# Per-token norm statistics held as one number per token, in four stages of a two-layer model

**Profiler page.** One profiled execution on the slowest core, in us unless ns is written; L12 is line 12 of the kernel. 1 busy time (PEld: TensorE's weight loads), 2 busy tenths in 40 slices (PEclk: granted clock), 3 DMA queues, 4 the chain that ended last, 5 costly groups with the idle time before them and its releaser, 6 DMA issues. The chain is left out here.

```text
span 4809.0 us, 192113 instructions
## 1 busy us (share of the span) xinstructions
PE 4210.8 (88%) x74016; PEld 3351.0 (70%) x74017; DVE 3900.8 (81%) x6510; ACT 3381.0 (70%) x5947; POOL 2752.5 (57%) x3197
## 2 busy tenths in 40 slices
PE   7898875697454799999999999999999999999996
PEld 4444432375231688888887888888887888788884
DVE  5777757643446899999999999989999999999996
ACT  4555521254223688978997898879987898889994
POOL 3222213634221777767776777767776777677771
PEclk9999977798776999999999999999999999999997
DMA  3000003252210211121111211121112111121110
GB/s 150 1 0 0 0 0 118 88 200 77 95 59 19 67 44 48 41 63 46 47 48 51 57 43 48 42 65 42 48 43 59 47 48 44 40 67 45 48 43 30
DMA packets 141883, 255.16 MB, mean 53 GB/s; under 512 B 34160, under 2 KB 56944, under 8 KB 137072
## 3 DMA queue, kind: packets, MB, share of 16 engines
q1 hardware_dynamic: 133520, 235.49, 16.7%
q0 software_dynamic: 8192, 17.84, 1.3%
HBM read 70.76 MB, written 44.04 MB: 24 GB/s over the span
## 5 line engine op out<-in xcount | busy, mean ns | idle before, releaser
L2522 POOL TENSOR_TENSOR d_rc<-d_rc,d_rs 128x512 f32<-128x512 f32 x768 | 963.6, 1276 | 473.4 <-DVE d_rs L2605 459.1
L2532 POOL TENSOR_TENSOR d_rc<-d_rc,d_inv 128x1024 f32<-128x1024 f32 x384 | 722.9, 1903 | 121.2 <-DVE d_inv L2626 120.9
L2088 PE MATMUL d_pair<-d_W_high,d_xs_high 128*128 128x512 f32 x1152 | 519.0, 451 | 122.4 <-DVE d_W_low L2591 42.5
L2605 DVE TENSOR_TENSOR d_rc<-d_pair,d_rot 128x512 f32<-128x512 f32 x768 | 528.1, 688 | 89.1 <-ACT d_sq L2337 72.6
L2337 ACT ACTIVATE d_sq<-d_pair 128x512 f32<-128x512 f32 x768 | 435.2, 597 | 139.0 <-PE d_pair L2088 133.9
L2605 DVE TENSOR_TENSOR d_rs<-d_pair,d_rot 128x512 f32<-128x512 f32 x768 | 523.0, 681 | 0.0
L2088 PE MATMUL d_pair<-d_W_low,d_xs_high 128*128 128x512 f32 x1152 | 461.0, 400 | 1.5 <-issue 1.5
L2088 PE MATMUL d_pair<-d_W_high,d_xs_low 128*128 128x512 f32 x1152 | 461.5, 401 | 0.4 <-issue 0.4
L2615 DVE TENSOR_REDUCE d_ss<-d_sq 128x16 f32<-128x1024 f32 x384 | 448.3, 1210 | 0.0
L2235 PE MATMUL d_pair<-d_OT,d_Wo 128*128 128x128 f32 x3072 | 383.6, 279 | 0.0
L2132 PE MATMUL d_pair<-d_ident,d_rc 128*128 128x128 f32 x3072 | 368.2, 273 | 1.0 <-ACT d_sq L2337 1.0
(11 more groups left out here) (370 smaller groups left out, 11146.5 us busy)
## 6 DMA issues: line engine op xcount, KB each, us to landing
d_VW<-d_V SPq DMA_DIRECT2D x768, 128.0 KB, 2.4
d_VW<-d_V SPq DMA_DIRECT2D x576, 64.0 KB, 2.0
leaf_rows<-a_zeros SPq DMA_DIRECT2D x12, 1152.0 KB, 14.7
q_xrow<-leaf_rows SPq DMA_DIRECT2D x24, 576.0 KB
leaf_out<-q_yrow SPq DMA_DIRECT2D x24, 512.0 KB
d_W_whole<-Wqkv_dram SPq DMA_DIRECT2D x7, 1536.0 KB, 6.7
f_xrow<-leaf_rows SPq DMA_DIRECT2D x8, 576.0 KB, 3.7
b_table<-q_w_dram SPq DMA_DIRECT2D x4, 1024.0 KB, 8.6
```

The lines of the kernel that those rows point to most:

```text
L2088: mm = nc.tensor.matmul(target, x_part[:, t.par, :], w_part[:, c, :], start=n == 0, stop=n == 2)
L2522: nc.gpsimd.tensor_tensor(own[:, :, a, :], own[:, :, a, :], other[:, :, 1 - a, :], ALU.add).then_inc(s[f"add{qk}_ready"], 1)
L2532: nc.gpsimd.tensor_tensor(heads(rc[:, t.par, half, :]), heads(rc[:, t.par, half, :]), inv[:, t.par, half, :].unsqueeze(2).to_broadcast([12 ...
L2605: ins = nc.vector.tensor_tensor(heads(target), heads(ps[:, j, :]), rot[:, t.par, half, cs, :].unsqueeze(1).to_broadcast([128, HP, DH]), AL ...
```

**Old kernel.**

| | us |
|---|---|
| time, median of 3 runs | 4807.64 (4807.0 to 4809.76) |
| the profiled execution, its span | 4809.0 |
| stage n: first n_xc starts, last b_XN product starts | 716.2, 755.6 |
| stage l: first l_r, last product | 1385.5, 1447.6 |
| stage c: first c_gates matmul, last product | 1452.2, 1544.9 |
| stage o: first o_r, last product | 4759.7, 4804.8 |
| one reciprocal of 128x512 on VectorE (median in n, l, c, o) | 3.346, 3.350, 3.344, 3.347 |
| one product of 128x512 on VectorE (the median in n, l and o) | 0.692 |

**Reference program.**

```python
def _layernorm(x, axis=-1):  # (x - mean) / sqrt(var + 1e-5)
    ...
x = L0_attn_x                                            # (16, 256, 128)
x = _layernorm(x + _L0_attn_ref(x, ...))                 # inside causal_attention
# _L0_ffn_ref begins with:  (stage n)
    mu = jnp.mean(x, -1, keepdims=True)
    sd = jnp.std(x, -1, ddof=1, keepdims=True)
    xn = (x - mu) / jnp.sqrt(sd + 1e-05)
    ...                                                  # tree-routed feed-forwards, attention
x = _layernorm(x + _L0_ffn_ref(x, ...))                  # stage l
# _L1_attn_ref:  (stage c, with the norm behind it)
    g = jnp.einsum('bsd,ed->bse', x, Wg) + bg            # v and d alike
    x_scan = jax.nn.sigmoid(g) * jnp.tanh(v)
    a = 0.001 + 0.998 * jax.nn.sigmoid(d)
    return _scan_causal(x_scan, a)                       # h = a_t * h + x_t
x = _layernorm(x + _L1_attn_ref(x, ...))
x = _layernorm(x + _L1_ffn_ref(x, ...))                  # six layers, then stage o
```

**Modification.** The variance is now made with the squares as the weights and one column of the constant matrix as the moving data, so that it comes out as one number per token (128 partitions x 4 columns for a batch). The root and the reciprocal are taken of 128x4. Four matmuls of the broadcast reciprocals with the identity then spread a batch to 128x512 in PSUM, where VectorE reads it. The loops of each stage put up to four batches in flight. In stage l the two additions are split: the one that doesn't need the gathered rows is made for all batches first. In stage o the addition goes from VectorE to GpSimd and the square from GpSimd to ScalarE. In the scan the gates have five PSUM banks and two SBUF buffers. The identity and the scan's weights and biases are loaded with the input.

```diff
@@ standardise @@
-                nc.tensor.matmul(ps[:, 2 + b % 2, :], var_w[:], xsq[:, b % 2, :], start=True, stop=True).then_inc(s["var_done"], 1)
+                for t in range(BTILES):                      # BTILES = 4
+                    mm = nc.tensor.matmul(ps_var[:, b % 2, t:t + 1], xsq[:, b % 3, 128 * t:128 * t + 128], var_w[:],
+                                          start=True, stop=True)
+                mm.then_inc(s["var_done"], 1)
...
+            def spread(b):
+                pe.wait_ge(s["inv_ready"], b + 1)
+                if b >= 2:
+                    pe.wait_ge(s["xn_ready"], b - 1)
+                for t in range(BTILES):
+                    mm = nc.tensor.matmul(ps_inv[:, b % 2, 128 * t:128 * t + 128], inv[:, b % 2, t:t + 1].to_broadcast([128, 128]),
+                                          ident[:], start=True, stop=True)
+                mm.then_inc(s["spread_done"], 1)
+
+            for i in range(NB + 3):
+                if i < NB:
+                    mean(i)
+                if 2 <= i < NB + 2:
+                    var(i - 2)
+                if i >= 3:
+                    spread(i - 3)
...
-                nc.vector.tensor_tensor(XN[:, BT * b:BT * b + BT], xc[:, b % 4, :], inv[:, b % 2, :], ALU.mult).then_inc(s["xn_ready"], 1)
...
+                nc.vector.tensor_tensor(XN[:, BT * b:BT * b + BT], xc[:, b % 4, :], ps_inv[:, b % 2, :], ALU.mult).then_inc(s["xn_ready"], 1)
@@ add_and_norm @@
+            for i in range(NB + 4):
+                if leaf is not None and i < NB:
+                    turned(i)
+                if 1 <= i < NB + 1:
+                    mean(i - 1)
+                if 3 <= i < NB + 3:
+                    var(i - 3)
+                if i >= 4:
+                    spread(i - 4)
...
+            for i in range(NB + 2):                          # ScalarE, in stages l and o
+                if i < NB:
+                    squared(i)
+                if i >= 2:
+                    deviation(i - 2)
...
+                    nc.gpsimd.tensor_tensor(flat(r[:, b % 3, :]), pair(b), flat(Y[:, BT * b:BT * b + BT]), ALU.add)\
+                        .then_inc(s["r_ready"], 1)           # GpSimd, in stage o
...
+            def presummed(b):                                # VectorE, in stage l, all 8 before the loop
+                part = flat(Y[:, BT * b:BT * b + BT])
+                nc.vector.tensor_tensor(part, part, pair(b), ALU.add).then_inc(s["presum"], 1)
@@ gated_scan @@
-        gate = sb("gate", [128, 3, BT])
+        gate = sb("gate", [128, 2, 3, BT])
...
+                    job = 3 * b + n
+                    if job >= GATE_BANKS:                    # GATE_BANKS = 5
+                        pe.wait_ge(s["gate_ready"], job - GATE_BANKS + 1)
+                    nc.tensor.matmul(ps[:, job % GATE_BANKS, :], W[:, n, :], pair(b), start=True, stop=True).then_inc(s["gates_done"], 1)
...
+            for i in range(NB + 4):
+                if i < NB:
+                    gates(i)
+                if 1 <= i < NB + 1:
+                    mean(i - 1)
+                if 3 <= i < NB + 3:
+                    var(i - 3)
+                if i >= 4:
+                    spread(i - 4)
...
+            for i in range(NB + 3):                          # ScalarE
+                if i < NB:
+                    gates(i)
+                if i >= 3:
+                    deviation(i - 3)
@@ build @@
+                sp.dma_start(ident[:], dram["ident"]).then_inc(s_const, 16)
+                sp.dma_start(C_W[:], dram["C_W"]).then_inc(s_const, 16)
+                sp.dma_start(C_bias[:], dram["C_bias"]).then_inc(s_const, 16)
                 sp.wait_ge(s_in, 16)
+                sp.wait_ge(s_const, 48)
```

More of the change, by code:

```diff
@@ L607, with standardise @@
 BT = BATCH * T
-LAG = 2
-def standardise(nc, dram, X, XN):
+BTILES = BT // 128
+def standardise(nc, dram, X, XN, ident):
     with ExitStack() as ctx:
@@ L617, in standardise @@
         mean_w = sb("mean_w", [128, 128])
-        var_w = sb("var_w", [128, 128])
+        var_w = sb("var_w", [128, 1])
         eps = sb("eps", [128, 1])
         xc = sb("xc", [128, 4, BT])
[L621 to L626, removed]
+        xsq = sb("xsq", [128, 3, BT])
+        sd = sb("sd", [128, 2, BTILES])
+        root = sb("root", [128, 2, BTILES])
+        inv = sb("inv", [128, 2, BTILES])
+        ps = ctx.enter_context(nc.psum_tensor("n_ps", [128, 2, 512], F32))
+        ps_var = ctx.enter_context(nc.psum_tensor("n_var", [128, 2, 512], F32))
+        ps_inv = ctx.enter_context(nc.psum_tensor("n_spread", [128, 2, 512], F32))
+        names = "memset_done mean_done xc_ready xsq_ready var_done sd_ready root_ready inv_ready spread_done xn_ready".split()
         s = {n: ctx.enter_context(nc.semaphore("n_" + n)) for n in names}
@@ L682, in centre, with inverse, scaled @@
                                         ps[:, b % 2, :].rearrange("p (s t) -> p s t", t=T), ALU.subtract).then_inc(s["xc_ready"], 1)
-            def scaled(b):
+            def inverse(b):
                 dve.wait_ge(s["root_ready"], b + 1)
                 if b >= 2:
-                    dve.wait_ge(s["xn_ready"], b - 1)
+                    dve.wait_ge(s["spread_done"], b - 1)
                 nc.vector.reciprocal(inv[:, b % 2, :], root[:, b % 2, :]).then_inc(s["inv_ready"], 1)
-                dve.wait_ge(s["inv_ready"], b + 1)
-                nc.vector.tensor_tensor(XN[:, BT * b:BT * b + BT], xc[:, b % 4, :], inv[:, b % 2, :], ALU.mult).then_inc(s["xn_ready"], 1)
[L692 to L696, removed]
+            def scaled(b):
+                dve.wait_ge(s["spread_done"], b + 1)
+                nc.vector.tensor_tensor(XN[:, BT * b:BT * b + BT], xc[:, b % 4, :], ps_inv[:, b % 2, :], ALU.mult).then_inc(s["xn_ready"], 1)
+            for i in range(NB + 3):
+                if i < NB:
+                    centre(i)
+                if 2 <= i < NB + 2:
+                    inverse(i - 2)
+                if i >= 3:
+                    scaled(i - 3)
 def routed_feed_forwards(nc, dram, src, modules, act_func, rows_dram, out_dram, scattered, gathered, bias_dram, table, pos):
@@ L1406, in add_and_norm @@
         xc = sb("xc", [128, 4, BT])
[L1407 to L1411, removed]
+        xsq = sb("xsq", [128, 3, BT])
+        std = sb("std", [128, 2, BTILES])
+        rstd = sb("rstd", [128, 2, BTILES])
+        ps = ctx.enter_context(nc.psum_tensor(f"{tag}_ps", [128, 2, 512], F32))
+        ps_var = ctx.enter_context(nc.psum_tensor(f"{tag}_var", [128, 2, 512], F32))
+        ps_rstd = ctx.enter_context(nc.psum_tensor(f"{tag}_spread", [128, 2, 512], F32))
+        names = "memset_done turned presum r_ready mean_done xc_ready xsq_ready var_done std_ready rstd_ready spread_done x_ready".split()
         s = {n: ctx.enter_context(nc.semaphore(f"{tag}_{n}")) for n in names}
@@ L1437, in _ @@
         def _(pe):
-            if leaf is not None:
-                pe.wait_ge(s["ident_in"], 16)
             pe.wait_ge(s["memset_done"], 2)
@@ L1444, in turned @@
                 if b >= 2:
-                    pe.wait_ge(s["added"], b - 1)
-                for t in range(4):
-                    mm = nc.tensor.transpose(ps_f[:, b % 2, 128 * t:128 * t + 128], F[:, 4 * b + t, :], ident[:])
+                    pe.wait_ge(s["r_ready"], b - 1)
+                for t in range(BTILES):
+                    mm = nc.tensor.transpose(ps_f[:, b % 2, 128 * t:128 * t + 128], F[:, BTILES * b + t, :], ident[:])
                 mm.then_inc(s["turned"], 1)
@@ L1459, in var, with spread @@
                     pe.wait_ge(s["std_ready"], b - 1)
[L1460 to L1475, removed]
+                for t in range(BTILES):
+                    mm = nc.tensor.matmul(ps_var[:, b % 2, t:t + 1], xsq[:, b % 3, 128 * t:128 * t + 128], mean_w[:, 0:1],
+                                          start=True, stop=True)
+                mm.then_inc(s["var_done"], 1)
+            def spread(b):
+                pe.wait_ge(s["rstd_ready"], b + 1)
+                if b >= 2:
+                    pe.wait_ge(s["x_ready"], b - 1)
+                for t in range(BTILES):
+                    mm = nc.tensor.matmul(ps_rstd[:, b % 2, 128 * t:128 * t + 128], rstd[:, b % 2, t:t + 1].to_broadcast([128, 128]),
+                                          ident[:], start=True, stop=True)
+                mm.then_inc(s["spread_done"], 1)
+            for i in range(NB + 4):
[7 more added lines that the diff above has]
+                    spread(i - 4)
         @block.scalar
@@ L1490, in deviation @@
                     act.wait_ge(s["rstd_ready"], b - 1)
[L1491 to L1498, removed]
+                nc.scalar.activation(std[:, b % 2, :], ps_var[:, b % 2, 0:BTILES], ACT.Sqrt, bias=eps[:, 0:1]).then_inc(s["std_ready"], 1)
+            for i in range(NB + 2):
[3 more added lines that the diff above has]
+                    deviation(i - 2)
         @block.gpsimd
@@ L1533, in centre, with inverse, scaled, fast_feedforward_block @@
```

(105 more changed lines are left out.)

102 lines of the change are left out of this document (44 added, 58 removed).

**Estimate beforehand.** Only the four norm stages, about 240 of 4807.64 us, were to move, TensorE replacing the reciprocal as limit. Gains of 3 (n), 7 (o), 23 plus 2 (c), 18 (l) gave about 53, leaned to 57: 4751 us, between 4731 and 4774.

**Outcome.** Run time went down by 1.7%.

| | before | changed |
|---|---|---|
| time, median | 4808.70 us (4807.0 to 4813.6, 4 runs) | 4721.88 us (4717.6 to 4729.9, 4 runs) |
| the profiled execution, its span | 4809.0 | 4728.0 |
| ratio | | 0.9825, 95% interval 0.9811 to 0.9839 |

What follows compares the result with a forecast made beforehand.

Steps and rivals of the forecast that it cites:

- the reciprocal: Norm stages: the 3.35 us full-tile reciprocal lies on the path, VectorE the limit in n and o; it all but vanishes.
- TensorE becomes the limit: After the change TensorE, no longer VectorE, limits n, o and c; VectorE needs only some 1.5 us per batch in n, o.
- TensorE's price per batch: n and o: 1.0 + 1.1 + 1.1 = 3.2 us per batch, c 6.3, at full clock; 3.7 and 7.2 expected.
- the filling that was added on top: Stage n: 7 us of filling added to 8 x 3.7, giving 37 us; stage c: 12 added to 58.
- The clock: Granted TensorE clock, 0.68 and 0.74 when partly idle, expected about 0.9 once busier, so 3.7 and 7.2 us per batch.
- c and the early weights: Stage c gains 23 us, and 2 more for the weights loaded early.
- Stage l: Cannot end before its gathers, the last issued at 1411.5 us; ends near 1430 instead of 1448, gain 18.
- Stage c: TensorE needs 7.2 us per batch; 58 plus 12 us instead of 93, gain 23.
- The way to the other side: TensorE stays at half clock, n, c and o batches pay double, ending near 4836 us; slower given 0.02.

**Why the prediction was right in direction and 29 us short.**

The change replaces a 128x512 reciprocal by one number per token in four norm stages (n, l, c with the scan, o), and lengthens their pipelines. It took the kernel from 4808.70 to 4721.88 us.

**The main cause is the reciprocal, and that was forecast.** It took 3.35 us for a full tile and takes 0.17 to 0.18 us for 128x4. With the reciprocal shortened in the old kernel, and the division left out with it, the time was 4725.81 us (ratio 0.9824), nearly all of the gain. With a full-size reciprocal put back into the changed kernel it was 4792.80 us. Stages n and o then took 42.1 and 50.3 us, no less than the 40.1 and 45.9 of the old kernel: in those the longer pipelines bring nothing by themselves. In stage c they do (below).

**TensorE becomes the limit: right.** In stage n it is busy 21.95 of 22.7 us. With each spreading matmul made twice, stage n grew by 7.2 us and its pitch, the time from one batch to the next, from 2.65 to 3.54 us.

**The step that failed is TensorE's price per batch.** The forecast summed the durations of isolated groups, 1.0 for a mean and 1.1 each for variance and spreading, to 3.2 us, and divided by a clock of 0.9, which it wrote as 3.7 (it is 3.6). In the running stage the starts are 0.86, 0.81 and 0.98 us apart, 2.65 together. Each duration holds about 0.15 us in which the next group already runs. The Trainium skill tells this on its page "TensorE: Matmul & The Clock Gate", in "Step-by-step: what each phase is for": the drain of one matmul overlaps the fill of the next, so that a stream costs less than its parts one by one. The trace agrees: the durations 1.02, 0.95 and 1.14 sum to 3.11, and the pitch is 2.65. For c the same sum gave 6.3, and 7.2 with the clock, where the pitch is 5.4 (scans begin at 1454.13, 1459.65 and 1465.01, the first 5.5 and the second 5.36 apart). That is 8 x 1.05 = 8 us too much in each of n and o and 8 x 1.8 = 14 us in c, 31 us in all, about half from the durations and half from the division by the clock.

**The second step is the filling that was added on top.** The forecast took 8 pitches and 7 us more for n. Eight pitches are 21.2 us and the stage took 22.7: the first batches run before variance and spreading have begun, so TensorE is at work while the pipeline fills. In n that was 5.5 us too much, and in o, where some 9 us had been set beside 8 pitches and 7.4 were measured, 2 us. In c it went the other way: 59.8 us less 8 x 5.4 is 17 us, where 12 had been set, in part because the stage empties at half clock (next paragraph).

**The clock: a stage-wide average put on the wrong batches.** 0.9 was set for all. It was 0.93 over stage n and 0.83 over c and o, no bad guess of the average, but it was 1.00, the level of 2.4 GHz, in the steady batches of all three. The low part, at 0.50, lies outside them: in the first 3 us of n, among the first batches of o and c, and in the last 17 us of c. At the end of c, with no gates left to make, TensorE waited 2.5 us for a centring; the clock fell within that wait, and the last products came 3.4 us apart:

```profile
1473.25 0.69 DVE L1824 TENSOR_TENSOR X<-c_xc,c_spread 128x512 f32<-128x512 f32 x1 [1.44 <-PE c_spread L1724]
...
1476.66 0.69 DVE L1824 TENSOR_TENSOR X<-c_xc,c_spread 128x512 f32<-128x512 f32 x1 [1.44 <-PE c_spread L1724]
```

In stage o, which empties at 1.00, they stood 1.8 us apart (4719.32, 4721.11, 4722.89). So the pitch should not have been divided, and the low clock belonged to the filling and emptying.

| stage | gain forecast | gain measured in the profiles |
|---|---|---|
| n | 3 | 17.4 |
| o | 7 | 17.3 |
| c and the early weights | 25 | 33.6 + 2.3 |
| l | 18 | 15.7 (18.3 when run again) |

**Stage l: right in size and for the right reason, with a loss inside it.** Its end is set by 32 gathers at 1.25 us and what stands behind the last. The changed kernel took 61.1 and 58.5 us. With the reciprocal alone shortened and the old pairs of batches kept, the stage took 51.2: the long pipeline costs here, since TensorE's wait for the gathered rows stands ahead of work that is ready. With the changed kernel in pairs it took 54.3 us, about 1 us of that gain from gathers that start sooner.

**Stage c: TensorE's work was rightly taken as its limit, and how the gain divides stays in part open.** The forecast had c bound by TensorE, which it is in its steady part (20.75 of 22.0 us busy). Shortening the reciprocal alone gave 18.6 us (93.4 to 74.8), and would have given some 25 (an estimate) had that kernel not held ScalarE's root back for the product as well. The new structure with the long reciprocal gave 21.6 (71.8); both gave 33.6. Of the structure, three gate banks and one gate buffer instead of five and two made no difference (58.0 us). With the small statistics but the old order of the steps the stage took 93.2 us, all of its gain lost: each batch then closes a ring of spreading, gates, scan and reciprocal of 10.89 us. In that kernel the place of the spreading was chosen for the test, and no run took back the doubled buffers of the deviations in the new order, so what share is the order's and what the buffers' is not shown.

**The way to the other side did not come.** It had TensorE at half clock throughout. The granted clock was 1.00 in the steady part of n, c and o; it was 0.50 only in parts of their filling and emptying.

A combination of the best form of each stage (l in pairs, shorter lags in c, o's addition on VectorE) took 4715.08 us against 4721.32 for the changed kernel beside it. That is 0.9808 of the kernel before, with an interval (0.9795 to 0.9821) that overlaps the changed kernel's (0.9809 to 0.9836), so the 6 us between them are likely but not sure.

**What to carry to other kernels.**

Price a busy TensorE by the distance between starts in a full stream, never by durations of lone groups; take the clock of the steady batches and not the average of the stage; and do not add the filling on top of work that runs during it. A per-token number on 128 partitions should be made 4 columns wide before it meets a slow operation; but the matmuls that spread it back run in the order of TensorE's queue. Queue them late enough that their numbers are there when their turn comes, for all that stands behind them waits with them (10.89 us per batch instead of 5.4 in stage c). Where a stage is fed by gathers, keep few batches between the wait and the end.

**What the runs showed of the hardware that was not expected.**

GpSimd's indirect DMAs took 1.45 to 1.49 us to issue when they began while VectorE added two SBUF tiles, and 0.94 to 0.98 without; moving the additions away brought the first sum with gathered rows 1.5 us earlier. With two additions ahead instead of eight one issue was slow instead of three. The Trainium skill's page "GPSIMD Engine Reference", section "Specifications", has GpSimd's SBUF interfaces shared with VectorE, with contention when VectorE has two SBUF inputs; the trace agrees.

The same shows the other way round in the kernel whose reciprocal alone was shortened. Its timeline in stage n:

```profile
725.60 1.04 POOL L673 TENSOR_TENSOR n_xsq<-n_xc 128x512 f32<-128x512 f32 x1 [1.23 <-PE n_ps L645]
725.64 1.55 DVE L690 TENSOR_TENSOR b_XN<-n_xc,n_root 128x512 f32<-128x512 f32 x1
```

VectorE's product of two SBUF tiles took 1.55 us beside GpSimd's square. The last two of the same stage, with no square beside them, took 0.69 (at 736.36 and 738.50), as in the old kernel; so did the product of the changed kernel, which reads one of the two from PSUM.

A pause of TensorE of 0.2 us went with 4 us more of a stage. With lags one batch shorter, stage n had a pause of 0.20 and 0.19 us behind its second mean, a granted clock of 0.54 and 0.55 in its first 11 us, and took 26.7 and 26.6 us. With the longer lags there was no such pause, the clock was 0.85 to 0.86 and the stage took 22.7 to 22.8 us in five executions. The last 17 us of stage c are the other place: after a pause of 2.5 us TensorE worked on at a granted clock of 0.50, nearly without rest, to the end of the stage. No run changed a pause and nothing else, so the cause is read from the rows and not shown by a test.
